# Weights, x rows and roots moved within the filling steps of a fused two-network graph kernel

### What is the reference?

```python
h = relu(layernorm(x))
x = x + elu(softmax_masked(leaky(f1[:, :, None] + f2[:, None, :])) @ h)    # f1, f2: two dots of each row of h
h = relu(layernorm(x)); y = h
for l in range(3):
    s = leaky(y @ aw[l, :d] (i) + y @ aw[l, d:] (j) + ab[l])
    agg = softmax(where(adj + eye > 0, s, -inf)) @ y
    z = layernorm(y + agg, g1[l], beta1[l])
    ff = gelu(z @ W1[l] + b1[l]) @ W2[l] + b2[l]      # 256 -> 1024 -> 256
    y = layernorm(z + ff, g2[l], beta2[l])
out = x + y
```

### What was edited?

- The first layer's raw weights are issued on the DMA queue ahead of step -3 instead of step -4, in front of the constants' loads, and the second layer's behind them.
- x rows of groups 2 to 4 are issued one step ahead of their use.
- The bias shifts of layers 0 and 1 both run in step -3.
- The halves of the first layer's weights: ScalarE's high halves in steps -3 and -2 (one k each) ahead of the norms; VectorE's low halves of W1 at the end of the same steps; GpSimd's low halves of W2 in steps -2 and -1, four pieces before and four behind the input root.
- The copy of the vectors v_row stands behind the first statistics.
- In filling steps the first half of the first network's dots runs before the made rows' shift.
- In step -1 the exponentials of the next unit run before the made rows and elus, and GpSimd's scaling of rows waits for the dots of unit 2.
- The sum of rows waits for h_scaled instead of h_ready.

```diff
--- before.py
+++ after.py
@@ -415,13 +415,18 @@
 
             def first_weights():
 
+                raw_weights(0)
+                constants()
+                raw_weights(1)
+
+            def constants():
+
                 sp.dma_start(beta1_col[:, :, :], beta1.rearrange("l (k p) -> p l k", p=P),
                              allow_slow_non_contiguous=True).then_inc(const_in, 16)
                 sp.dma_start(g1_col[:, :, :], g1.rearrange("l (k p) -> p l k", p=P),
                              allow_slow_non_contiguous=True).then_inc(const_in, 16)
                 sp.dma_start(b1_col[:, :, :], b1.rearrange("l (c p) -> p l c", p=P),
                              allow_slow_non_contiguous=True).then_inc(const_in, 16)
-                raw_weights(0)
                 sp.dma_start(aw_row[:, :, :], spread(attn_w)).then_inc(aw_in, 16)
                 sp.dma_start(ab_col[:, :], spread(attn_b)).then_inc(aw_in, 16)
 
@@ -437,13 +442,13 @@
             def body(st):
                 s = st.s
                 v0, v1, v2, v3 = early(s), middle(s), late(s), end(s)
-                if v0 and not ahead(v0) and v0 not in (1, 2):
-                    sp.wait_ge(h0_ready, st.nth0(v0 - 2 if v0 in (3, 4) else v0 - 1, T))
-                    sp.dma_start(x_rows(v0)[:, :, :], pick(x_u, st, v0)).then_inc(
-                        x_odd_in if v0 == 3 else xin_in, 32 if v0 == 4 else 16)
-                if v0 == 1:
-                    sp.wait_ge(h0_ready, st.nth0(0, T))
-                    sp.dma_start(x_rows(2)[:, :, :], pick(x_u, st, 2)).then_inc(xin_in, 32)
+                if v0 in (1, 2, 3):
+                    sp.wait_ge(h0_ready, st.nth0(v0 - 1, T))
+                    sp.dma_start(x_rows(v0 + 1)[:, :, :], pick(x_u, st, v0 + 1)).then_inc(
+                        x_odd_in if v0 == 2 else xin_in, 16 if v0 == 2 else 32)
+                elif v0 and v0 != 4 and not ahead(v0):
+                    sp.wait_ge(h0_ready, st.nth0(v0 - 1, T))
+                    sp.dma_start(x_rows(v0)[:, :, :], pick(x_u, st, v0)).then_inc(xin_in, 16)
                 if v3 is not None and v3 < CH:
                     sp.wait_ge(x1_ready, st.nth0(v3))
                     sp.dma_start(pick(r_u, st, v3), elu_r[:, :, :]).then_inc(r_out, 16)
@@ -516,7 +521,7 @@
                 if v is not None and ahead(v):
                     sp.dma_start(xin[0][:, :, :], pick(x_u, st, v)).then_inc(xin_in, 16)
 
-            steps(sp, body, {-4: first_weights, -3: lambda: raw_weights(1), -2: other_weights})
+            steps(sp, body, {-3: first_weights, -2: other_weights})
 
             sp.wait_ge(y_out, 16 * U)
             sp.wait_ge(r_out, 16 * G)
@@ -670,8 +675,11 @@
                     next_scores()
                     first_scores()
                     first_aggregates()
-                    if -4 <= s <= -2:
-                        bias_shifts(s + 4)
+                    if s == -3:
+                        bias_shifts(0)
+                        bias_shifts(1)
+                    if s == -2:
+                        bias_shifts(2)
                     row_turns()
                     turns()
                     return
@@ -699,14 +707,13 @@
 
         @block.scalar
         def _(act):
-            def high_halves(l):
+            def high_halves(l, k):
 
                 act.wait_ge(const_in, 16 * 3)
                 act.wait_ge(w_in[l], 16 * 2 * K1)
-                for k in range(K1):
-                    act.activation(w1_hi[:, l, k, :], raw1[l][k][:, :], ACT.Copy,
-                                   scale=g1_col[:, l, k:k + 1]).then_inc(w_hi_ready, 1)
-                    act.activation(w2_hi[:, l, k * HC:(k + 1) * HC, :], raw2[l][k][:, :, :], ACT.Copy).then_inc(w_hi_ready, 1)
+                act.activation(w1_hi[:, l, k, :], raw1[l][k][:, :], ACT.Copy,
+                               scale=g1_col[:, l, k:k + 1]).then_inc(w_hi_ready, 1)
+                act.activation(w2_hi[:, l, k * HC:(k + 1) * HC, :], raw2[l][k][:, :, :], ACT.Copy).then_inc(w_hi_ready, 1)
 
             def late_half(l, k, second):
 
@@ -841,16 +848,19 @@
                     turned0()
                     next_above()
                     first_above()
+                    if s in (-3, -2):
+                        high_halves(0, s + 3)
                     first_norm()
                     first_rows()
                     high_rows()
+                    if s == -1:
+                        next_exps()
                     make_rows()
                     elus()
-                    next_exps()
+                    if s < -1:
+                        next_exps()
                     first_exps()
                     turned()
-                    if s == -4:
-                        high_halves(0)
                     return
 
                 if live(s):
@@ -901,16 +911,18 @@
                 dve.wait_ge(pro, done[0])
 
             link(dve.memset(neg_half[:, :], -0.5))
-            dve.wait_ge(v_ps, 1)
-            link(dve.tensor_copy(v_row.rearrange("p a d -> p (a d)"), ps_s[:, :]))
-
-            def low_halves(l):
-
-                for k in range(K1):
-                    dve.wait_ge(w_hi_ready, 2 * (K1 * l + k) + 1)
-                    dve.scalar_tensor_tensor(out=w1_lo[:, l, k, :], in0=raw1[l][k][:, :],
-                                             scalar=g1_col[:, l, k:k + 1], in1=w1_hi[:, l, k, :].bitcast(F32),
-                                             op0=ALU.mult, op1=ALU.subtract).then_inc(w1_ready, 1)
+
+            def take_vectors():
+
+                dve.wait_ge(v_ps, 1)
+                link(dve.tensor_copy(v_row.rearrange("p a d -> p (a d)"), ps_s[:, :]))
+
+            def low_halves(l, k):
+
+                dve.wait_ge(w_hi_ready, 2 * (K1 * l + k) + 1)
+                dve.scalar_tensor_tensor(out=w1_lo[:, l, k, :], in0=raw1[l][k][:, :],
+                                         scalar=g1_col[:, l, k:k + 1], in1=w1_hi[:, l, k, :].bitcast(F32),
+                                         op0=ALU.mult, op1=ALU.subtract).then_inc(w1_ready, 1)
 
             def late_low_half(l, k, second):
 
@@ -1018,21 +1030,21 @@
                         row_dots(st.nth, s + 3, dots[(s + 3) % 2], xb[(s + 3) % 2],
                                  lambda j: aw_row[:, l3, j * D:(j + 1) * D], dots_ready, junk, graphs)
 
-                def first_dots():
+                def first_dots(graphs=range(T)):
                     if v0 is not None:
                         if s >= 0:
                             dve.wait_ge(h0_ready, st.nth0(v0, T))
                         if live(s + 3) and s >= 0:
                             dve.wait_ge(dots_ready, st.nth(s + 3, 2 * T))
                         row_dots(st.nth0, v0, dots0, h0[v0 % 2], lambda j: v_row[:, j, :], dots0_ready, junk,
-                                 made=h0_ready if s < 0 else None)
+                                 graphs, made=h0_ready if s < 0 else None)
 
                 def sum_rows():
                     if live(s + 1):
 
                         dve.wait_ge(rinv_ready, st.nth(s + 1))
                         if live(s):
-                            dve.wait_ge(h_ready, st.nth(s))
+                            dve.wait_ge(h_scaled, st.nth(s))
                             dve.wait_ge(zt_ps, st.nth(s))
                         if live(s + 2):
                             dve.wait_ge(dots_ready, st.nth(s + 2, 2 * T))
@@ -1160,6 +1172,8 @@
                 if s < 0:
                     input_statistics()
                     input_variance()
+                    if s == -FILL:
+                        take_vectors()
                     sum_rows()
                     first_variance()
                     next_lows()
@@ -1167,8 +1181,9 @@
                     first_lows()
                     input_shift()
                     made_variance()
+                    first_dots(range(T // 2))
                     made_shift()
-                    first_dots()
+                    first_dots(range(T // 2, T))
                     low_rows()
                     next_dots(range(T))
                     first_heads()
@@ -1178,8 +1193,8 @@
                     elu_sums()
                     next_inverses()
                     first_inverses()
-                    if s == -4:
-                        low_halves(0)
+                    if s in (-3, -2):
+                        low_halves(0, s + 3)
                     return
 
                 if live(s - 1):
@@ -1294,13 +1309,13 @@
                 pool.wait_ge(ve_ready, nth(u))
                 pool.tensor_tensor(rs[:, :], ve[:, :], neg_half[:, :], ALU.pow).then_inc(rs_ready, 1)
 
-            def low_halves(l):
-
-                for k in range(K1):
-                    pool.wait_ge(w_hi_ready, 2 * (K1 * l + k) + 2)
-                    for c in range(HC):
-                        ins = pool.tensor_tensor(w2_lo[:, l, k * HC + c, :], raw2[l][k][:, c, :],
-                                                 w2_hi[:, l, k * HC + c, :].bitcast(F32), ALU.subtract)
```

(15 more changed lines are left out.)

### What did one profiled run look like?

How to read it: one execution, slowest core, us unless ns; L and a number is a source line. 1 busy time by engine, 2 the same in 40 slices (tenths; PEclk the granted TensorE clock), 3 DMA queues, 4 the chain that set the end, 5 groups by cost and what they waited for, 6 DMA issues and landing times.

```text
span 2754.2 us, 53331 instructions
## 1 busy us (share of the span) xinstructions
PE 2652.4 (96%) x16771; PEld 2388.7 (87%) x16868; DVE 2139.7 (78%) x7999; ACT 2201.9 (80%) x4494; POOL 1677.8 (61%) x2181
## 2 busy tenths in 40 slices
PE   4699999999999999999999999999999999999997
PEld 3688988898889898988898989898888898998997
DVE  6998787877787877787877888877888767677674
ACT  4889888888888888888887888888888777777774
POOL 4466666557676556566666566555676554454555
PEclk7899999999999999999999999999999999999999
DMA  6222222222122212122322121212132211111121
GB/s 203 75 73 85 70 94 73 77 74 94 63 93 66 77 64 74 51 76 81 100 74 88 45 81 66 78 56 89 60 104 81 68 36 52 42 46 53 50 64 54
DMA packets 118590, 203.43 MB, mean 74 GB/s; under 512 B 12801, under 2 KB 85537, under 8 KB 118305
## 3 DMA queue, kind: packets, MB, share of 16 engines
q1 hardware_dynamic: 118304, 199.97, 22.5%
HBM read 116.05 MB, written 83.89 MB: 73 GB/s over the span
## 4 chain that ended last, share of the span: by engine, by line
PE 72%; DVE 12%; POOL 8%; issue 5%; ACT 2%; DMA 1%; SPq 0%; DVEq 0%; POOLq 0%; ACTq 0%
PE bank L605 33%; PE bank L588 27%; PE ps_u L564 7%; POOL xo L374 3%; DVE g_lo L988 3%; DVE st L962 2%; POOL rs L1295 2%; PE ps_u L646 2%; PE ps_s L559 2%; DVE ub L1081 2%; PE ps_s L551 1%; POOL hb L374 1%; DVE ub L957 1%; ACT g_hi L862 1%; ACT bank L864 1%
## 5 line engine op out<-in xcount | busy, mean ns | idle before, releaser
L605 PE MATMUL bank<-w_hi,g_hi 128*128 128x256 f32 x3072 | 890.9, 290 | 15.4 <-DVE g_lo L988 15.2
L605 PE MATMUL bank<-w_hi,g_lo 128*128 128x256 f32 x3072 | 865.8, 282 | 0.0
L605 PE MATMUL bank<-w_lo,g_hi 128*128 128x256 f32 x3072 | 864.4, 281 | 0.0
L862 ACT ACTIVATE g_hi<-bank,b_eff 128x512 fp32r<-128x512 f32 x768 | 529.7, 690 | 334.2 <-PE bank L588 327.9
L988 DVE TENSOR_TENSOR g_lo<-bank,g_hi 128x512 fp32r<-128x512 f32 x768 | 519.5, 687 | 201.5 <-ACT bank L864 186.2
L588 PE MATMUL bank<-zt_hi,w_hi 128*128 128x512 f32 x1536 | 632.6, 412 | 9.3 <-DVE g_lo L988 5.6
L588 PE MATMUL bank<-zt_hi,w_lo 128*128 128x512 f32 x1536 | 607.4, 395 | 0.0
L588 PE MATMUL bank<-zt_lo,w_hi 128*128 128x512 f32 x1536 | 606.3, 395 | 0.0
L605 PEld LDWEIGHTS bank<-w_hi,g_hi 128*128 128x128 f32 x3072 | 579.5, 189 | 24.1 <-DVE g_lo L988 22.9
L605 PEld LDWEIGHTS bank<-w_lo,g_hi 128*128 128x128 f32 x3072 | 579.8, 189 | 0.8
L605 PEld LDWEIGHTS bank<-w_hi,g_lo 128*128 128x128 f32 x3072 | 579.2, 189 | 0.0
(11 more groups left out here) (96 smaller groups left out, 4141.1 us busy)
## 6 DMA issues: line engine op xcount, KB each, us to landing
xb<-x_scratch SPq DMA_DIRECT2D x88, 512.0 KB, 4.0
x_scratch<-xo SPq DMA_DIRECT2D x64, 512.0 KB, 4.8
xin<-in_x SPq DMA_DIRECT2D x38, 512.0 KB, 4.7
r_scratch<-elu_r SPq DMA_DIRECT2D x32, 512.0 KB, 3.0
xin<-r_scratch SPq DMA_DIRECT2D x32, 512.0 KB, 4.7
out<-xo SPq DMA_DIRECT2D x32, 512.0 KB, 3.6
m<-m_scratch SPq DMA_DIRECT2D x96, 128.0 KB, 3.7
x_scratch<-h SPq DMA_DIRECT2D x24, 512.0 KB, 2.9
```

Of the source, the lines that this page charges most:

```text
L605: mm = pe.matmul(y, g[:, c, r * P:(r + 1) * P], w[:, l, c, :], start=(c == 0 and n == 0), stop=(c == C - 1 and n == 2))
L862: act.activation(g_hi[:, c, :], block_in, ACT.Gelu, bias=bias).then_inc(g_hi_ready, 1)
```

### What were the times without the change?

| what | value |
|---|---|
| median of 3 runs | 2756.68 us (2756.49 to 2758.12) |
| the profiled execution's own time | 2756.02 us |
| its span in the profile | 2754.2 us |
| granted TensorE clock, mean of the span | 0.987 |
| busy: TensorE, VectorE, ScalarE, GpSimd | 2652.4, 2139.7, 2201.9, 1677.8 us |
| chain that ended last, by engine | TensorE 72%, VectorE 12%, GpSimd 8% |
| window 44 to 64 us: TensorE busy, clock | 8.37 of 20 us, 0.59 |
| window 82 to 106 us: VectorE, ScalarE busy | 22.48, 18.06 of 24 us |
| window 124 to 151 us: TensorE busy, clock | 26.95 of 27 us, 1.00 |

### What happened to the run time?

Run time stayed within half a per cent, down by 0.28%.

| what | before | after |
|---|---|---|
| median | 2756.36 us (9 runs, 2755.39 to 2758.12) | 2748.66 us (9 runs, 2747.71 to 2750.49) |
| the profiled execution's own time, its span | 2756.02, 2754.2 us | 2747.82, 2746.0 us |
| granted TensorE clock, mean of the span | 0.987 | 0.988 |
| busy: TensorE, VectorE, ScalarE, GpSimd | 2652.4, 2139.7, 2201.9, 1677.8 us | 2657.8, 2136.6, 2200.4, 1676.9 us |

The ratio is 0.9972, with a 95% interval of 0.9962 to 0.9982: 7.7 us faster. The work of the engines is the same within 6 us; what changed is where they wait in the filling. In these and the later runs the kernel before came out at medians of 2756.36, 2756.47 and 2756.73 us, so a difference of some 0.4 us between two kernels means nothing.

The account below looks back on a forecast made before the run. TensorE was taken to bind from step 1 on, with the change acting only in the filling before. Terms -2 - 6.5 - 1.3 - 2 + 6.5 - 1.5 gave about -7, with overlap -8 us: 2748.5 us, range 2741.5 to 2755.

Parts of the forecast that it names:

- the 1.2 us more that the forecast took for overlapping waits: Across the filling: the summed terms gave about -7 us, and a little more where waits overlap made it -8 us.
- That the filling's gain comes off the end nearly whole: In the first hundred microseconds, before TensorE binds: a microsecond taken there should come off the end nearly whole.
- Step -6, the first statistics ahead of the vectors' copy, 2 us: Filling start: first statistics no longer stand behind the vectors' copy at 8.71 us; about 2 us saved.
- Step -4, 6.5 us saved: Adjacency load's 9.5 us wait behind weights and GpSimd's 8.45 us of w_lo leave the filling step; 6.5 us saved.
- Step -3, 3 us saved less 1.7: GpSimd's root no longer behind w_lo: 3 us saved, less 1.7 us for half of VectorE's w_lo ending the step.
- Steps -2 and -1, 6.5 us given back: Late filling: w_lo pieces delay roots, made rows, dots and masks, and VectorE's other half costs 1.7 us; together about 6.5 us lost.
- The split of the dots, 2 us: Steps -3 to -1: split dots fill the 1.1 us wait for the made rows' root; about 2 us together.
- Step -1's slowed dots, 4 us for VectorE and 1 to 2 us at the end: GpSimd's scaling waits for dots slowed to 0.93 us; VectorE gains 4 us, ScalarE lets 1 to 2 us through.
- The way to the other side, weights that land too late: Weights miss ScalarE's need in step -3, pieces lengthen both following steps by 5 us or more; ends at 2760 us; slower 0.06.

### Why the forecast total held while two of its terms missed

The forecast was 2748.5 us and the kernel took 2748.66 us. That the filling would gain and the rest keep it was foreseen; two of the terms were wrong by about 4 us each, in opposite directions, and that they cancelled is luck. The terms added up to 6.8 us; the 1.2 us more that the forecast took for overlapping waits had no row behind them.

**Main cause of the outcome.** The filling steps, in which no large matmul runs, are 7.0 us shorter at the end of step 0, and the lead stays to the end (7.7 us in the medians), as TensorE is busy for 99% of the time behind the filling in both kernels. Three parts add up: moving the vectors' copy behind the first statistics gave 3.2 us alone (2753.25 against 2756.47 us); the weights moved a step later with the x rows a step ahead 1.4 us alone (2755.10 us); the three orders (the first network's dots split around the made rows' shift, and in step -1 the exponentials ahead of the elus and GpSimd's scaling behind the dots) 2.9 us, which is what the kernel lost when they were put back (2751.53 us), 2.1 of it by the split of the dots (2750.73 us with the split alone put back). The 1.4 us alone are within the noise of the times; the trace has the end of step 0 1.2 us earlier. The changed wait of the sum of rows, for h_scaled from step 0 on, was not measured alone.

**That the filling's gain comes off the end nearly whole**: right. 7.0 us at the end of step 0, 7.7 us in the time.

**Step -6, the first statistics ahead of the vectors' copy, 2 us**: right in kind, low in size, as 3.2 us came. The rows landed in time for the statistics to start at 4.99 us instead of 9.43 us, and the shift came 3.3 us earlier (9.49 against 12.77 us).

**Step -4, 6.5 us saved**: the step that failed. It went from 19.04 to 17.05 us, 2.0 us. GpSimd's weight halves and VectorE's left the step as foreseen, and VectorE was free at about 35 us. But it must have the attention weights before step -3, and their loads had moved with the others, behind 2 MB of weights and the constants: it waited 4.21 us for the last of them, 1.5 KB that landed at 39.2 us. The prediction followed the loads to the halves that use them and left out VectorE's wait for all attention weights at the start of step -3, a line between two steps (dve.wait_ge(aw_in, 16 * 2)). With these two loads issued first, step -4 is 12.45 us long, 6.6 us less than before, which is the forecast's size; yet the kernel gained only 1.3 us over the changed one (2747.40 us), since step -3 grew from 16.90 to 20.26 us: some 1.8 us of waits for ScalarE and 1.6 us for a store that stood late on the queue. So even where the local sum held, 6.5 us of step -4 were never there for the end.

**Step -3, 3 us saved less 1.7**: nearly, and for the reason given. With weights and x rows alone it went from 19.51 to 17.69 us, 1.8 against 1.3 us, and VectorE's wait of 2.93 us for GpSimd's root was gone.

**Steps -2 and -1, 6.5 us given back**: the other failure. It rested on eight pieces of GpSimd's weight halves in step -2, at 1.06 us each. There are four, two before and two behind the root, 3.8 us together in place of 8.5. GpSimd was idle for 1.4 to 3.4 us before each root that follows pieces, so they delayed none, in step -1 neither. With weights and x rows alone step -2 grew by 2.5 us and step -1 by 0.1 us: 2.7 us in place of 6.5. VectorE's own half is 1.6 us of it, as foreseen; the other 0.9 us are two VectorE instructions that were longer where they ran beside pieces (0.64 instead of 0.16 us, 1.39 instead of 0.95 us).

**The split of the dots, 2 us**: right, 2.1 us when it alone was put back. It came in steps -3 and -2 (0.8 us each), where the prediction had it lost in step -2; in step -1 it moved nothing. Without it step -4 also ended 0.25 us later.

**Step -1's slowed dots, 4 us for VectorE and 1 to 2 us at the end**: right that ScalarE takes most of it. VectorE's dots ended 3.0 us earlier in the step (18.7 instead of 21.7 us after its start); at the end a little less arrived than forecast, 0.8 us, together with the exponentials' new order. TensorE had the first block done 4.6 us before ScalarE could take it, where it was 0.34 us late before. With GpSimd's scaling and the exponentials in their old order, the split put back as well, the step was 22.74 us long; in the changed kernel it is 22.16 us.

**The way to the other side, weights that land too late**: it lay on the same queue, but elsewhere. ScalarE did not wait for the weights, and the two steps with the pieces grew by 2.7 us in all. With the x rows alone put back to their old place, behind those loads, VectorE waited 8.95 us for them: 2754.93 us, 6.3 us more, which uses up most of the gain. Loading the rows ahead is what made the weights' new place bearable.

### What carries over to other kernels?

When a batch of loads is moved, list every wait on a semaphore that any load of the batch, or any behind it, raises: a small load at the end of the batch can hold an engine that needs nothing of the large ones. Before giving a saving in one stage its full length, ask what stands behind it at the next stage; a wait taken away here (4.2 us) was worth 1.3 us. And count the iterations of a moved loop in the trace of before (it said x8 for both halves), not in the text of the diff.

### What did the runs show of the hardware?

The time that SyncE takes to issue one load is not fixed; it differed with what was issued in front. After the change the raw weights took 0.43 to 0.51 us each, the strided constants behind them 0.65, 1.28 and 2.60 us (b_col, 12 KB), and aw_row behind those 2.19 us. With the attention weights in front of all, g_col took 3.82 us. In the kernel before, where the constants came first, they took 0.43, 0.58 and 0.55 us, and the first of the raw weights behind them 2.53 us, as its chain shows:

```profile
20.43 0.58 SPq L420
...
21.05 0.55 SPq L422
...
21.64 2.53 SPq L411
```

From 40 to 52 us after the change the queue moved 400 GB/s, and up to 434 GB/s in single slices of 0.85 us (437 in the kernel before). The Trainium skill, in "DMA: Bandwidth & Descriptors", section Specifications, gives 435 GB/s as the fabric's ceiling; the trace agrees within 1%.

VectorE's dots, with two inputs in SBUF, take 0.42 us alone and 0.93 us while GpSimd scales rows. With GpSimd's scaling held back until the dots are done, those of step -1 took 0.42 us each, but for one of 0.82 us beside the start of a mask. GpSimd was slower too: its pieces of the weights took 0.73 us each, but 1.7 us for one of each pair that ran beside VectorE's weight half. The Trainium skill, in "GPSIMD Engine Reference", section Specifications, says that GpSimd shares its SBUF interfaces with VectorE and contends with VectorE instructions that have two SBUF inputs; the trace agrees.

TensorE's bias shifts, all for two layers in step -3, spanned 13.65 us for 64 small matmuls, at a granted clock of 0.50 (1.2 GHz) over the step, in which TensorE was busy from end to end. TensorE's transposes of the exponentials stood behind them, and ScalarE waited 2.89 us for these; VectorE held the step, so the runs do not show a cost.
